# In a four-layer decoder kernel, the softmax reciprocal is issued behind the row normalisations and the routing operations on VectorE

## The diff under test

In layers 1 to 3 both norms and the routing operations are moved between the row sums and the reciprocal. Layer 0 keeps its order. Nothing is added, removed or resized: the two new functions, `second_norm` and `first_norm`, hold the waits and the `tensor_scalar` of the removed blocks word for word.

```diff
+                    def second_norm():
+                        if is_tile(t - 2):
...
+                    def first_norm():
+                        n = t + 4
+                        if is_tile(n):
...
-                    if routed:
-                        routing(a.l, t, 0)
-
                     if is_tile(t - 1):
                         dve.wait_ge(s.x_done, a.tile0 + t)
-                    if is_tile(t - 2):
-                        T, q = a.tile0 + t - 2, (r + 3) % 4
-                        done(dve, s.xT2_done, T - 2)
-                        dve.wait_ge(s.rstd_done, NORM_STEPS * a.l + t + 4)
-                        dve.tensor_scalar(normalised(t - 2, r % 2), ...).then_inc(s.xn2_done, 1)
+                    if a.l == 0:
+                        second_norm()
...
-                    if routed:
-                        routing(a.l, t, 1)
...
                     if routed:
-                        routing(a.l, t, 2)
+                        routing(a.l, t, 0)
...
                         dve.tensor_reduce(zsum[:, p, 0:H], ...).then_inc(s.sum_done, 1)
+                    if routed:
+                        routing(a.l, t, 1)
+                    if a.l:
+                        second_norm()
+                    if routed:
+                        routing(a.l, t, 2)
+                    if a.l:
+                        first_norm()
+                    if routed:
+                        routing(a.l, t, 3)
+                    if is_tile(n):
                         dve.wait_ge(s.sum_done, T + 1)
                         done(dve, s.probs_done, T - 2)
                         dve.reciprocal(zinv[:, p, 0:H], zsum[:, p, 0:H]).then_inc(s.zinv_done, 1)
-                    if routed:
-                        routing(a.l, t, 3)
                     if between:
                         between()
-
-                    n = t + 4
-                    if is_tile(n):
-                        T = a.tile0 + n
-                        dve.wait_ge(s.rstd_done, NORM_STEPS * a.l + t + 5)
-                        done(dve, s.xT_done, T - 2)
-                        dve.tensor_scalar(xn[:, r % 2, :], tokens(n), ...).then_inc(s.xn_done, 1)
+                    if a.l == 0:
+                        first_norm()
```

More of the change, by code:

```diff
@@ L1229, in step @@
                 def step(t, r, i, between=None):
+                    def second_norm():
+                        if is_tile(t - 2):
+                            T, q = a.tile0 + t - 2, (r + 3) % 4
+                            done(dve, s.xT2_done, T - 2)
+                            dve.wait_ge(s.rstd_done, NORM_STEPS * a.l + t + 4)
+                            dve.tensor_scalar(normalised(t - 2, r % 2), tokens(t - 2), moments[:, q, 1, 0:1],
+                                              inverse[:, q, 1, 1:2], ALU.subtract, ALU.mult).then_inc(s.xn2_done, 1)
+                    def first_norm():
+                        n = t + 4
+                        if is_tile(n):
+                            T = a.tile0 + n
+                            dve.wait_ge(s.rstd_done, NORM_STEPS * a.l + t + 5)
+                            done(dve, s.xT_done, T - 2)
+                            dve.tensor_scalar(xn[:, r % 2, :], tokens(n), moments[:, r, 0, 0:1],
+                                              inverse[:, r, 0, 1:2], ALU.subtract, ALU.mult).then_inc(s.xn_done, 1)
                     if is_tile(t - 1):
@@ L1243, in step @@
                         dve.bn_stats(stats[:, r, :], tokens(t + 4)).then_inc(s.stats_done, 1)
-                    if routed:
-                        routing(a.l, t, 0)
                     if is_tile(t - 1):
                         dve.wait_ge(s.x_done, a.tile0 + t)
-                    if is_tile(t - 2):
-                        T, q = a.tile0 + t - 2, (r + 3) % 4
-                        done(dve, s.xT2_done, T - 2)
-                        dve.wait_ge(s.rstd_done, NORM_STEPS * a.l + t + 4)
-                        dve.tensor_scalar(normalised(t - 2, r % 2), tokens(t - 2), moments[:, q, 1, 0:1],
-                                          inverse[:, q, 1, 1:2], ALU.subtract, ALU.mult).then_inc(s.xn2_done, 1)
+                    if a.l == 0:
+                        second_norm()
                     if a.l == 3 and is_tile(t - 3):
@@ L1296, in step @@
                         dve.reciprocal(zinv[:, p, 0:H], zsum[:, p, 0:H]).then_inc(s.zinv_done, 1)
-                    if routed:
-                        routing(a.l, t, 3)
                     if between:
                         between()
-                    n = t + 4
-                    if is_tile(n):
-                        T = a.tile0 + n
-                        dve.wait_ge(s.rstd_done, NORM_STEPS * a.l + t + 5)
-                        done(dve, s.xT_done, T - 2)
-                        dve.tensor_scalar(xn[:, r % 2, :], tokens(n), moments[:, r, 0, 0:1],
-                                          inverse[:, r, 0, 1:2], ALU.subtract, ALU.mult).then_inc(s.xn_done, 1)
+                    if a.l == 0:
+                        first_norm()
                 return step
```

## The program it belongs to

```python
x = x + tanh(g_xattn[l]) * xattn_l(layernorm(x), ctx)   # 16 batches x 256 tokens x 128
x = x + tanh(g_ffn[l])   * ffn_l(layernorm(x))
# xattn: q, k, v per head; softmax over 64 context keys; 8 heads in layer 0, 16 in layers 1 to 3
# ffn 0: two bottleneck adapters per batch   ffn 1, 2: the two best of 8 experts per token
#   (scores, top two, softmax or softmax then top two; layer 2 adds two shared experts)
# ffn 3: quantised gated unit; its input scale needs max |layernorm(x)| over all tokens
```

## The kernel as it stood

| | |
|---|---|
| time, median of 3 runs | 1257.62 us (1257.01 to 1258.4) |
| span of the profiled execution (first to last instruction) | 1256.8 us |
| mean granted PE clock over the span | 0.960 of full speed |
| busy: PE, PE weight load, DVE, ACT, POOL | 1130.8, 807.5, 1020.0, 583.6, 776.6 us |
| attention of layer 0, 1, 2, 3, roughly | 15 to 165, 193 to 445, 547 to 800, 934 to 1183 us from the start |

### One profiled run, no edit

One profiled execution on the slowest core, in us unless ns is written; L12 is line 12 of the kernel. 1 busy time (PEld: TensorE's weight loads), 2 busy tenths in 40 slices (PEclk: granted clock), 3 DMA queues, 4 the chain that ended last, 5 costly groups with the idle time before them and its releaser, 6 DMA issues. The chain is left out here.

```text
span 1256.8 us, 22986 instructions
## 1 busy us (share of the span) xinstructions
PE 1130.8 (90%) x6949; PEld 807.5 (64%) x6950; DVE 1020.0 (81%) x2218; ACT 583.6 (46%) x1234; POOL 776.6 (62%) x1011
## 2 busy tenths in 40 slices
PE   7999897999999889888899999899999999989653
PEld 5666563666666677866666766678885676656413
DVE  3899755888999867768999999656767999998496
ACT  2555432554444423444455445223435455545465
POOL 2555513765467874429998887872407988896213
PEclk7999997999999989999999999999999999999875
DMA  7995020000000013631111110012601111110002
GB/s 197 375 404 219 1 77 1 1 2 1 2 10 20 22 39 84 161 95 18 18 20 20 19 25 22 31 33 76 171 22 16 20 19 18 20 14 1 1 0 67
DMA packets 82350, 74.12 MB, mean 59 GB/s; under 512 B 10009, under 2 KB 69826, under 8 KB 82114
## 3 DMA queue, kind: packets, MB, share of 16 engines
q1 hardware_dynamic: 65346, 60.13, 14.9%
q0 software_dynamic: 16896, 12.64, 5.8%
HBM read 26.97 MB, written 45.78 MB: 58 GB/s over the span
## 5 line engine op out<-in xcount | busy, mean ns | idle before, releaser
L767 POOL TENSOR_TENSOR arena<-arena,zinv 128x1024 f32<-128x1024 f32 (+1 forms) x128 | 238.8, 1865 | 56.4 <-DVE zinv L1296 56.0
L1934 PEld LDWEIGHTS OX<-arena,pT 128*128 128x128 f32 x1792 | 209.8, 191 | 56.5 <-issue 55.9
L1934 PE MATMUL OX<-arena,pT 128*128 128x128 f32 x1792 | 229.7, 280 | 10.9 <-ACT pT L1038 7.5
L1272 DVE TENSOR_REDUCE nmax<-S 128x16 f32<-128x1024 f32 (+1 forms) x128 | 139.7, 1091 | 38.0 <-PE S L1934 28.0
L1934 PE MATMUL S<-arena,xT 128*128 128x512 f32 (+1 forms) x320 | 161.4, 603 | 1.1 <-ACT arena L1018 0.8
L2130 PE MATMUL PT<-ident,arena 128*128 128x128 f32 x896 | 123.8, 278 | 16.5 <-POOL arena L767 16.1
L2130 PEld LDWEIGHTS PT<-ident,arena 128*128 128x128 f32 x896 | 98.2, 141 | 62.4 <-POOL arena L767 50.1
L1292 DVE TENSOR_REDUCE zsum<-arena 128x16 f32<-128x1024 f32 (+1 forms) x128 | 137.7, 1075 | 0.0
L1038 ACT ACTIVATE pT<-PT 128x512 f32<-128x512 f32 x224 | 123.5, 598 | 27.3 <-PE PT L2130 26.8
L1283 DVE TENSOR_TENSOR arena<-S,nmax 128x1024 f32<-128x1024 f32 (+1 forms) x128 | 136.0, 1062 | 0.0
L977 ACT ACTIVATE arena<-arena 128x1024 f32<-128x1024 f32 (+1 forms) x128 | 120.9, 945 | 21.7 <-DVE arena L1283 21.1
(11 more groups left out here) (348 smaller groups left out, 2353.3 us busy)
## 6 DMA issues: line engine op xcount, KB each, us to landing
x_sorted<-q_in SPq DMA_DIRECT2D x37, 387.0 KB, 11.7
y_sorted<-q_in SPq DMA_DIRECT2D x37, 384.0 KB, 9.1
arena<-x_sorted SPq DMA_DIRECT2D x62, 129.0 KB, 2.3
y_sorted<-arena SPq DMA_DIRECT2D x62, 128.0 KB, 2.1
x<-in_x SPq DMA_DIRECT2D x4, 512.0 KB, 8.5
out<-x SPq DMA_DIRECT2D x8, 256.0 KB, 2.3
x<-y_sorted,pos POOLq DMA_INDIRECT x96, 3.4
moe_flat<-in_L_gate_up_T SPq DMA_DIRECT2D x1, 1280.0 KB, 7.1
```

What stands on the lines that cost most here:

```text
L767: pool.tensor_tensor(pr, pr, z, ALU.mult).then_inc(s.probs_done, 1)
L1272: dve.tensor_reduce(nmax[:, p, 0:H], sc, AX.X, ALU.max, negate=True).then_inc(s.max_done, 1)
L1934: return pe.matmul(out, lhsT, rhs, start=start, stop=stop)
```

## Timing with the edit

Run time went down by 0.58%.

| | before | after |
|---|---|---|
| median of 5 runs | 1257.62 us (1256.57 to 1259.59) | 1251.81 us (1248.98 to 1253.67) |
| ratio, 95% interval | | 0.9942 [0.9927, 0.9956] |
| span of the profiled execution | 1256.8 us | 1247.2 us |
| DVE busy | 1020.0 us | 875.7 us |

The change makes the kernel 5.8 us faster by the medians (forecast 7.2, range 1242.5 to 1257); the ratio with its interval stands for 5.5 to 9.2 us. The profiled pair differs by 9.6 us.

A forecast was written before the change was run, and what follows sets the result against it. PE was taken as the bound, with DVE full only from waiting inside the held norm. The terms summed to -7.15 us: 1256.8 - 7.2 = 1249.6 us of span, plus 0.8 for the median, 1250.4 us; range 1242.5 to 1257.

The forecast's parts named there:

- The held norm: Second norm on DVE, held by POOL's multiplication at about 1.9 us; its group's mean falls from 1094 ns to below 400.
- Waits for `x`: Attention, layers 1 to 3: PE regains 2.6 + 3.8 + 0.9 us; 0.4 returns in layer 2 as waits for the multiplication.
- The drains and the layer starts: Later reciprocal uncovered at layer ends: +0.35 us at the starts of layers 1 and 2, +0.3 in last steps of three layers.
- the POOL-bound steps: First ten steps of layer 2, bound by POOL: the 7.8 us of waits stay, +0.5 us, bounds 0 and +3.
- Layer 3, forecast -0.9 and -0.8: Layer 3: 0.9 us of PE's waits for `x` regained, and 0.8 us gained in the steps that round weights.
- The rounding steps: Layer 3's weight-rounding steps, POOL-bound with 3.0 us of waits, entered up to 1.2 us ahead: -0.8 us, bounds 0 and -1.2.
- The later reciprocal beside the indirect DMA: Layers 2 and 3, t up to 21: the reciprocal, 0.4 to 0.65 us later, is hidden behind the DMA issue's 1.6 us.
- The openings: `between()` behind the first norm in opening steps: layer 2 gains 1.2 us, layer 3 loses 0.6 us, nothing in layer 1.
- (b): Layers 2 and 3, t up to 21: norms and indirect DMA collide, 1257 to 1265 us, say 1260; chance 0.12.
- the prediction's own sign: Layers 2 and 3: if L705, the indirect DMA's issue, or the norms beside it lengthen, the collision rival (b) is right.
- (c): PE's waits for `x` only become waits for the multiplication: about 1256.5 us, no change; chance 0.13.
- (d): DVE was the bound after all, PE's modelled ends hiding idle time; layer 3 and layer 1's late steps gain: 1238 us; chance 0.15.

The follow-up runs named there:

- `between()` ahead again: On top of norms only, layer 3's weight rounding moved from POOL to DVE and, in layer 3 alone, `between()` put back ahead of the first norm: 1244.97 us.
- second norm only: Of the change, only the second norm moved in layers 1 to 3; first norm and routing in their old places: 1250.18 us, 0.9954 of the kernel before.
- the splitting: On top of norms only, DVE instead of POOL splits the expert weights in layer 2's first ten steps: 1239.70 us, 0.9853 of the kernel before.
- norms only: Both norms moved as in the change in layers 1 to 3, routing operations left in their old places: 1247.16 us, 0.9907 of the kernel before.

## Afterwards

### Why the prediction held, point by point

**The held norm** is settled: 1094 ns to 464 ns in the mean of the group, with the mechanism shown by the kernel that starts the norm just ahead of the multiplication.

**Waits for `x`, forecast -7.3 and +0.4 back.** Right in kind, and the sizes changed places. Layer 1 gave 4.2 us in tiles 16 to 28, where I had 2.6. The view of waits counts idle time from the modelled ends of matmuls and leaves the short ones out. Before and after, the scores of one step and the router's matmul behind them:

```profile
383.23 1.88 PE L1934 MATMUL S<-arena,wd_all 128*128 128x512 f32 x4
385.92 0.39 PE L1934 MATMUL OX<-router_w,ra 128*128 128x8 f32 x2 [0.81 <-DVE x L1238]
```

```profile
380.92 1.88 PE L1945 MATMUL S<-arena,wd_all 128*128 128x512 f32 x4
382.63 0.28 PE L1945 MATMUL OX<-router_w,ra 128*128 128x8 f32 x2
```

From start to start that is 2.69 and 1.71, so 0.98 us were lost where the view says 0.81, and 0.1 more between the two router matmuls (0.39 against 0.28 for the pair). Two waits of 0.3 us are not in the view at all; with them and the three of about 1.0 the sum is 3.6, and the rest of the 4.2 lies in spacings too small to single out. Layer 2 gave 2.5 us in tiles 10 to 28 (the mean of three old stretches, 128.0, against 125.5) where I had 3.8 less 0.4; I had read it from one execution, and the two others with the old order there had less to lose. Even between the two profiles, 4.5 us of waits for `x` went from start to start and 1.4 us came back as waits for the multiplication, where I had 0.4. Its drain gave about 0.7.

**The drains and the layer starts, +0.65:** for the drains about +0.3 in layer 1, -0.7 in layer 2, +0.1 in layer 3, and +0.3 for tiles 0 to 10 of layer 2, where the POOL-bound steps (forecast +0.5) lie. The 8 us of waits there stayed, as forecast. Of the +0.35 for the starts of layers 1 and 2 nothing is to be seen in layer 2 (the last 60 matmuls before its first mark take 14.76 us before and 14.77 after); in layer 1 the same stretch varies by 3 us among the profiles, whatever the order, and can't be read.

**Layer 3, forecast -0.9 and -0.8:** about -0.8 in all by tiles 20 to 28 (60.0 to 60.5 for the old order, 59.4 for the new). With layer 3 alone changed it was 60.05, so what the layer gives by itself may be as little as 0.2. From start to start the one wait for `x` (1.06 us) is gone, and about as much came back in three waits for the multiplication. The rounding steps bound again sooner than I thought: the two longest waits of 1.37 and 1.86 us, from start to start, became 0.46 and 1.79.

**The later reciprocal beside the indirect DMA.** The prediction let the issue's 1.6 us hide it, and that was a misreading of the earlier trace rows: there the multiplication's record starts 1.11 us into the issue, not at its end. After the change it starts 1.45 us into it in layer 3's middle steps (1035.40 to 1036.85 above), 0.33 us behind the reciprocal. So the multiplication does come 0.34 us later beside the issue; that costs nothing because PE is the bound there (121.40 us in tiles 3 to 20).

**The openings, forecast -1.2 and +0.6.** Measured between the same two matmuls on either side: -1.17 (also -1.16 with layer 2 alone) and +0.55; with `between()` ahead again the latter is 0.00. Layer 2's wait, which was 1.90 us:

```profile
546.06 0.30 PE L2088 MATMUL OX<-ident,xn 128*128 128x128 f32 x1 [0.73 <-DVE xn L1245]
```

and layer 3's, where the product now stands behind the norm:

```profile
926.55 0.35 DVE L1245 TENSOR_SCALAR xn<-x,moments,inverse 128x128 f32<-128x128 f32 x1 [0.98 <-POOL inverse L738]
...
926.82 0.68 DVE L1786 TENSOR_TENSOR arena<-S,arena 128x512 f32<-128x512 f32 x1
...
927.65 1.13 PE L1945 MATMUL PT<-moe_flat,arena 128*128 128x128 f32 x8 [0.33 <-DVE arena L1786]
```

Layer 2's old opening can cost more than its wait. In three of the four profiles that have it (layer 1, layer 3 and second norm only), the granted clock fell behind the 1.90 us in which PE stood still, and the next 40 matmuls took 1.6 us longer than in the profile of before; none of the ten profiles with the new opening shows that. Four us just behind the wait, in before and then with layer 1 alone changed:

```profile
550.40:554.40 4.00, 4.00 (x31) 3.74 (x31) 0.69 (x1) 2.07 (x4) 0.75 (x2) 1.00 0.00 0
```

```profile
544.00:548.00 4.00, 4.00 (x18) 3.42 (x18) 0.00 (x0) 1.28 (x3) 0.74 (x2) 0.59 0.00 0
```

The forecast had no such term, and its one profile of before could not show it.

**Sum.** Layer 1 -3.9, layer 2 -3.0, layer 3 -0.8, the openings -0.6: -8.3 us by the stretches, with the kernels that have a layer's old order as the measure of before, and up to 1.6 more in executions where the clock falls at layer 2's old opening. The timed runs give -5.8 and -7.2 in two sets by their medians, with intervals of the ratios that reach 9.2 and 8.7. The forecast was -7.2. The mechanism held, but so near a hit is in part luck: layer 1 gave 1.6 us more than its term, layer 2's tiles 10 to 28 gave 0.9 less, layer 3 0.9 less and the drains about 0.9 more.

**The rivals.** (b) is wrong as a cost and partly right as a mechanism: a norm that starts 0.5 us into an indirect DMA's issue takes 0.6 us instead of 0.34 (1035.94 above, 597.82 with the splitting), and one that starts 0.8 us into it 0.41 (1036.19), so both end 1.1 to 1.2 us into it. The norm of the earlier trace rows was over before: it ran from 0.38 to 0.72. Together with the 20 norms of layer 0 in the group (532 ns in the mean, before and after), this keeps the group's mean at 464 ns, and by the prediction's own sign (the norms beside L705 lengthen) (b) was in part right. But the issue keeps its 1.63 us, and where POOL is the bound the ten tiles lose 0.3 us in all. (Its price for layer 3, 20 steps at 0.5 us, is 10 us and not 8.) (c) would have kept the waits; those for `x` are gone between the marks, and only part came back at the multiplication: in layers 1, 2 and 3 the waits for it went from 0.4, 8.2 and 3.0 us to 0.7, 9.4 and 2.4. (d), with VectorE as the bound, is excluded for layer 3's middle by tiles 3 to 20, 121.40 us at either load. Its premise that modelled ends hide idle time was right in layer 1, where 2.6 us of listed waits stood for 4.2. The weight-load share of PE stayed at 96 of 140 us while PE was the bound, so here it is no measure of PE's slack, and the Trainium skill's rule (page "Perfetto Trace Analysis", section "Identifying the Most-Contended Engine"), which takes weight-load busy time as PE's measure, pointed at the wrong engine.

### What to carry to other kernels

An instruction that is held while another engine's long one runs should be issued ahead of whatever releases that one. Directly behind it was as good for the second norm here, but four first norms were held in that place. The held engine's busy time says nothing of what this is worth, only the waits of the bounding engine do. Size those waits from the starts of its instructions and from more than one execution. When such a move frees an engine that was not the bound, the gain comes from giving it work of the engine that was: here 144 us of freed VectorE time brought about 6 us by themselves, and 20 instructions of splitting moved onto it brought about 8 more.

### What the runs showed that I had not expected

**The clock in layer 1's drain.** After the change, that stretch took 19.23 us instead of 17.86, though PE's listed waits in it were no longer (1.9 us against 2.0). The granted clock of 426 to 430 us, before and then after, and the matmuls in it after:

```profile
426.00:430.00 4.00, 3.17 (x25) 2.93 (x25) 3.97 (x8) 1.89 (x4) 3.00 (x4) 1.00 0.06 20
```

```profile
426.00:430.00 4.00, 3.91 (x19) 3.62 (x20) 0.62 (x4) 1.19 (x2) 3.51 (x6) 0.57 0.10 34
```

```profile
425.05 0.61 PE L1945 MATMUL S<-ones 128*128 128x128 f32 x4
426.09 1.52 PE L2141 MATMUL PT<-ident,arena 128*128 128x128 f32 x8 [0.43 <-POOL arena L767]
427.54 3.20 PE L1945 MATMUL OX<-arena,pT 128*128 128x128 f32 x16
```

Sixteen matmuls that take 2.02 us elsewhere took 3.20. The granted clock of 427 to 430 us was 0.50, so 1.2 instead of 2.4 GHz. Just before, PE had stood still for 0.80 us until 424.25 and for 0.43 us until 426.09; in the profile of before it stood still for 0.49 and 0.43 us at the same places, and the clock stayed. The same dip stands in four of the fourteen profiles at this place, that with layer 2 alone changed among them, which has layer 1 as it was (19.13 against 17.86 us), but not in the second profile of the changed kernel (18.17). It costs 1.1 to 1.3 us and is no part of the change. It comes at the ends of the other layers too: sixteen matmuls that take 1.75 us from the first start to the last took 2.87 in layer 2 in the second profile and 2.45 with layer 1 alone, and in layer 3 2.90 with norms only and 2.59 with second norm only. With the one at layer 2's old opening, a single profile is off by a microsecond or two for this alone.

**Lateness has two receivers.** 0.6 us more ahead of the reciprocal cost nothing in layer 3's dense steps and 0.2 us a tile in layers 1 and 2, by way of the addition to `x` behind it as much as of the multiplication it feeds.
